# A three-layer graph attention kernel: straight-line batch loops, and the last layer's one-hot matrix made by one comparison

## What was changed

In all layers the batch loops of every engine are written out, so that counts in waits and addresses are constants. The bf16 edge-to-node numbers are loaded straight into the buffer of the comparison, which then works in place, with waits on the loading queue in place of VectorE's. The index of a gather is read from the table of all indices. The banks of the sums go round over the batches without a restart. In layer 3 there are three banks of sums, one VectorE comparison a batch makes the fp32 one-hot matrix, the edge term is done in six groups of one or two slots with one bank for relu and two for the destination's rows, only two batches of it are made before the loop, and the scalings are dealt out anew (VectorE 5 to 3, GpSimd 4 to 5, ScalarE 2 to 3). The node features are loaded in six parts, the start's loads are put in another order, and the zeroing of the sums stands earlier.

```diff
+FACES = ((0, 2), (2, 4), (4, 6), (6, 8), (8, 10), (10, B))
+G = len(FACES)
-OWNER = ("VAVVAVAVVVV", "VAAAAAAAAAA", "AVPVVPAVPVP")
+OWNER = ("VAVVAVAVVVV", "VAAAAAAAAAA", "AVAPVPPVPPA")
+def faces(k):
+    if k == 0:
+        late = ((6, 0), (7, 1), (8, 2), (9, 3), (10, 4), (10, 5))
+        return [(i, 2, i) for i in range(G)] + [(p, 3, i) for p, i in late]
+    return [(p, k + 3, i) for i, p in enumerate((0, 2, 4, 6, 8, 9))] if k + 3 < K else []
-        ps_sum = ([bank[i] for i in (3, 4, 5, 6)], [bank[i] for i in (3, 4, 5, 6)], [bank[i] for i in (3, 4)])
-        ps_enc = [bank[i] for i in (5, 6, 7)]
+        ps_sum = ([bank[i] for i in (3, 4, 5, 6)], [bank[i] for i in (3, 4, 5, 6)], [bank[i] for i in (3, 4, 0)])
+        ps_enc = bank[5]
+        ps_hdst = [bank[i] for i in (6, 7)]
+        def sum_bank(l, t, s):
+            return ps_sum[l][(t.k * B + s) % len(ps_sum[l])]
         def batches(eng, body):
-            loops = (K - 3) // RING
-            with eng.Fori(0, loops) as j:
-                for u in range(RING):
-                    body(Batch(j, u), K)
-            for k in range(loops * RING, K):
+            for k in range(K):
                 body(Batch(k // RING, k % RING), K - k)
...
+                dve.wait_ge(s_flag, 16 * 5)
+                ch(v.memset(sums[:, :], 0.0))
...
                 def hot(t, l=l):
-                    need(dve, "hotp", 2 * (kk - 2))
-                    need(dve, "ad", kk - 2)
-                    dve.wait_ge(s_meta[l][t.u], (t.j + 1) * (16 * META[l]))
-                    done(v.tensor_scalar(onehotT[:, t.u, :], locb[:, t.u, :], pidx[:, :], None, ALU.is_equal), "hot")
+                    dve.wait_ge(s_early[l][t.u], (t.j + 1) * (16 * EARLY[l]))
+                    done(v.tensor_scalar(onehotT[:, t.u, :], onehotT[:, t.u, :], pidx[:, :], None, ALU.is_equal), "hot")
+                def hot_sums(t):
+                    need(dve, "agg", (2 * K + t.k - 2) * B)
+                    done(v.tensor_tensor(onehot[:, t.u, :, :], lane[:, :].unsqueeze(1).to_broadcast([P, B, P]),
+                                         loc_all[:, t.k * B:(t.k + 1) * B].unsqueeze(2).to_broadcast([P, B, P]),
+                                         ALU.is_equal), "hots")
...
+                def dot(t, i):
+                    n = t.k * G + i
+                    lo, hi = FACES[i]
+                    w = (hi - lo) * D
+                    need(dve, "enc", n + 1)
+                    need(dve, "encp", n + 1)
+                    done(v.tensor_tensor(prod[:, i % 2, 0:w], prod[:, i % 2, 0:w], ps_hdst[i % 2][:, 0:w], ALU.mult),
                          "prod")
...
 # TensorE
-                    need(pe, "add", (l * K + t.k) * B + (s - nb + 1 if s >= nb else 0))
+                    need(pe, "add", i + 1 - len(ps_sum[l]))
+                def encode(t, i):
+                    n = t.k * G + i
+                    need(pe, "enc", n)
+                    lo, hi = FACES[i]
+                    for s in range(lo, hi):
+                        r = m.matmul(ps_enc[:, (s - lo) * D:(s - lo + 1) * D], attrT[:, t.u, s * P:(s + 1) * P],
+                                     edgew3[:, :], start=True, stop=True)
+                    done(r, "facep")
+                    need(pe, "prod", n - 1)
+                    for s in range(lo, hi):
+                        b = pe.snap(regs[t.u][s], min_val=0, max_val=BLOCKS - 1)
+                        for j in range(3):
+                            r = m.matmul(ps_hdst[i % 2][:, (s - lo) * D:(s - lo + 1) * D],
+                                         onehotT[:, t.u, s * P:(s + 1) * P],
+                                         hnode3[:, bass.ds(b, 1), j, :].rearrange("p a f -> p (a f)"),
+                                         start=(j == 0), stop=(j == 2))
                     done(r, "encp")
```

More of the change, by code:

```diff
@@ L57 @@
 SELF = (True, True, False)
-META = tuple(h + 4 + 3 * (not s) for h, s in zip(HEADS, SELF))
+META = tuple(h + 3 for h in HEADS)
+EARLY = (1, 1, 4)
 HOTS = ((0, 6), (6, B))
-OWNER = ("VAVVAVAVVVV", "VAAAAAAAAAA", "AVPVVPAVPVP")
+OWNER = ("VAVVAVAVVVV", "VAAAAAAAAAA", "AVAPVPPVPPA")
 OWN = tuple({e: tuple(s for s in range(B) if o[s] == e) for e in "VAP"} for o in OWNER)
@@ L64 @@
 TROW = 4
-XFIRST = 6
+XPART = 4
 PAIRS = (BLOCKS + 1) // 2
@@ L243, in gat_kernel @@
         names = (
-            "hot hotp hotT "
+            "hot hotp hotT hots "
             "ad sc1 sc2 sc3 sc "
@@ L272, in gat_kernel @@
         s_passed = {}
-        s_x = [sem(f"s_x{i}") for i in range(2)]
+        s_x = [sem(f"s_x{i}") for i in range(FULL // XPART)]
         s_pad = sem("s_pad")
         s_w = sem("s_w")
+        s_late = sem("s_late")
+        s_apad = sem("s_apad")
         s_avec = [sem(f"s_avec{l}") for l in range(3)]
@@ L283, in gat_kernel @@
         s_parts = sem("s_parts")
-        s_index = [[sem(f"s_index{l}_{u}") for u in range(RING)] for l in range(3)]
+        s_early = [[sem(f"s_early{l}_{u}") for u in range(RING)] for l in range(3)]
         s_meta = [[sem(f"s_meta{l}_{u}") for u in range(RING)] for l in range(3)]
@@ L477, in _ @@
             mark("INDEX_DONE")
+            dve.wait_ge(p_pe, 22)
+            ch(v.tensor_copy(loc_all[:, :], bank[0][:, 0:SLOTS]))
+            ch(v.tensor_copy(lane[:, :], iota[:, :]))
+            mark("LANES_DONE")
             def edge_parts():
@@ L789, in period @@
                 def period(t, left, l=l):
-                    n1, n2, n3 = t.after(1), t.after(2), t.after(3)
+                    n1, n2, n3, n4 = (t.after(i) for i in (1, 2, 3, 4))
                     rescale(t, left)
+                    if l == 2 and t.k == 0:
+                        hot(n3)
+                    plan = faces(t.k) if l == 2 else []
                     for s in range(B):
[L793 to L801, removed]
                         if left > 1:
-                            if s == AT[l]["load"]:
-                                load(n1)
                             if s == AT[l]["tops2"]:
@@ L813, in period @@
                                 mask(n1)
+                        if s + LEAD[l] in OWN[l]["V"]:
+                            mul(t, s + LEAD[l])
+                        if left > 1 and s + LEAD[l] - B in OWN[l]["V"]:
+                            mul(n1, s + LEAD[l] - B)
+                        if s == AT[l]["hot"]:
+                            if l < 2 and left > 3:
+                                hot(n3)
+                            elif l == 2 and left > 4:
+                                hot(n4)
+                        if l == 2 and left > 2 and s == AT[l]["hot"] + 1:
+                            hot_sums(n2)
+                        if left > 1 and s == AT[l]["load"]:
+                            load(n1)
+                        now = [(k, i) for p, k, i in plan if p + 1 == s]
+                        for k, i in now:
+                            dot(Batch(k // RING, k % RING), i)
                         if left > 2:
@@ L824, in period @@
                                 bias_add(i + 2 * B)
[L825 to L830, removed]
+                        for k, i in now:
+                            dot2(Batch(k // RING, k % RING), i)
+                    for p, k, i in plan:
+                        if p == B - 1:
+                            dots_of(Batch(k // RING, k % RING), i)
                 kk = l * K
@@ L841, in _, with dots_of @@
                 t0, t1, t2 = (Batch(0, k) for k in range(3))
-                for t in (t0, t1, t2):
-                    hot(t)
-                if l == 0:
[L845 to L854, removed]
+                def dots_of(t, *groups):
+                    for i in groups:
+                        dot(t, i)
+                        dot2(t, i)
+                hot(t0)
+                if l == 0:
+                    dve.wait_ge(s_flag, 16 * 5)
+                    ch(v.memset(sums[:, :], 0.0))
+                hot(t1)
+                hot(t2)
+                if l < 2:
+                    for f in (scores, tops, tops2, links, links2, finish_tops, mask):
+                        f(t0)
+                    if l == 0:
+                        edge_weights()
+                else:
+                    hot_sums(t0)
+                    dots_of(t0, *range(G))
+                    for f in (scores, tops, tops2):
+                        f(t0)
+                    dots_of(t1, 0, 1)
+                    links(t0)
+                    links2(t0)
+                    dots_of(t1, 2)
+                    finish_tops(t0)
+                    dots_of(t1, 3)
                 for s in range(LEAD[l]):
@@ L857, in _ @@
                         mul(t0, s)
+                if l == 2:
+                    dots_of(t1, 4, 5)
+                    hot_sums(t1)
                 scores(t1)
                 tops(t1)
[L861 to L865, removed]
+                if l:
+                    dve.wait_ge(p_pool, 23 if l == 1 else 24)
                 load(t0)
@@ L936, in _, with early @@
                 H = HEADS[l]
```

(135 more changed lines are left out.)

234 lines of the change are left out of this document (106 added, 128 removed).

## What the kernel has to compute

```python
# layers 1 (4 heads) and 2 (1 head)
xW = (x @ W).reshape(n, heads, out_ch)
e = leaky_relu(alpha_s[src] + alpha_d[dst], 0.2)
w = exp(e - segment_max(e, dst)[dst]);  alpha = w / segment_sum(w, dst)[dst]
out = segment_sum(xW[src] * alpha[:, :, None], dst) + bias
# layer 3 (8 heads of 32)
enc = relu(edge_attr @ edge_W.T + edge_b).reshape(-1, 8, 32)
alpha = sum(h_src * a_src) + sum(h_dst * a_dst) + sum(enc * h_dst, -1)
```

## The kernel as it stood

| what | value |
|---|---|
| time, median of 3 | 2442.32 us (2439.75 to 2443.36) |
| the profiled execution's time, its span | 2431.28 us, 2429.4 us |
| busy over the span: TensorE, VectorE, ScalarE, GpSimd | 72%, 76%, 42%, 63% |
| 200 to 600 us, in layer 1: TensorE, VectorE, ScalarE, GpSimd busy | 310.6, 334.1, 165.3, 300.5 us |
| 780 to 1200 us, in layer 2: the same | 311.8, 266.7, 193.5, 319.1 us |
| 1600 to 2200 us, in layer 3: the same | 461.7, 493.3, 255.3, 343.5 us |
| granted TensorE clock in the last of these | 0.79 of full speed |
| zeroing of the sums in the first layer's start, on the chain of waits | 5.57 us at 123 us |

### One profiled run, no edit

How to read it: one execution, slowest core, us unless ns; L and a number is a source line. 1 busy time by engine, 2 the same in 40 slices (tenths; PEclk the granted TensorE clock), 3 DMA queues, 4 the chain that set the end, 5 groups by cost and what they waited for, 6 DMA issues and landing times.

```text
span 2429.4 us, 49749 instructions
## 1 busy us (share of the span) xinstructions
PE 1753.2 (72%) x8878; PEld 1055.8 (43%) x8879; DVE 1844.4 (76%) x5643; ACT 1018.6 (42%) x3430; POOL 1535.4 (63%) x1675
## 2 busy tenths in 40 slices
PE   4368777778765677777787667778777777787783
PEld 3245444444433354444454433444444444444441
DVE  5478888888896566666666766888888888888888
ACT  2233444344424354454454443444444444444444
POOL 2567777777745777777777474565555555655553
PEclk9578888888868788888887776788787787888876
DMA  5644444444612444544446122333333333333321
GB/s 153 150 129 133 139 139 143 137 136 138 192 35 72 131 131 131 137 131 132 136 131 175 57 71 79 86 107 92 91 103 86 104 89 94 107 88 97 102 69 54
DMA packets 145430, 273.39 MB, mean 113 GB/s; under 512 B 55607, under 2 KB 80306, under 8 KB 145289
## 3 DMA queue, kind: packets, MB, share of 16 engines
q0 software_dynamic: 64704, 182.91, 27.6%
q1 hardware_dynamic: 77452, 86.16, 11.8%
q10 hardware_dynamic: 3158, 3.20, 0.4%
HBM read 255.35 MB, written 17.20 MB: 112 GB/s over the span
## 4 chain that ended last, share of the span: by engine, by line
PE 30%; DVE 27%; issue 19%; POOL 9%; DVEq 6%; ACT 4%; DMA 4%; SPq 2%; POOLq 0%; ACTq 0%
PE bank L1485 15%; POOL rows L1128 7%; DVE sums L766 5%; PE bank L1499 5%; PE bank L1419 3%; DVE prod L772 3%; DVE dots L778 3%; DVE rows L755 3%; DVEq L787 3%; PE bank L1496 2%; DMA rows<-table,index 2%; DVEq L766 1%; ACT rows L1273 1%; DVE adsum L639 1%; DVE onehotT L629 1%
## 5 line engine op out<-in xcount | busy, mean ns | idle before, releaser
L1128 POOL DMA_INDIRECT rows<-table,index x1221 | 1190.4, 975 | 636.6 <-PE bank L1485 321.6
L1485 PE MATMUL bank<-rows,onehot 128*128 128x264 f32 (+1 forms) x2640 | 1015.6, 492 | 198.2 <-DVE sums L766 143.6
L766 DVE TENSOR_TENSOR sums<-sums,bank 128x264 f32 (+1 forms) x1320 | 552.6, 419 | 190.8 <-PE bank L1485 139.2
L1485 PEld LDWEIGHTS bank<-rows,onehot 128*128 128x128 f32 x2640 | 510.1, 230 | 380.3 <-DVE sums L766 207.2
L1273 ACT ACTIVATE rows<-rows,wgt 128x33 f32<-128x33 f32 (+2 forms) x1520 | 443.9, 369 | 0.2
L1280 ACT ACTIVATE prod<-bank 128x256 f32<-128x256 f32 x440 | 168.3, 383 | 408.3 <-PE bank L1499 406.9
L1228 ACT CAST onehot<-bank 128x768 f32<-128x768 bf16 x240 | 178.0, 743 | 331.5 <-PE bank L1419 328.6
L1499 PE MATMUL bank<-late,onehotT 128*128 x1320 | 259.8, 314 | 0.0
L755 DVE TENSOR_TENSOR rows<-rows,wgt 128x260 f32<-128x260 f32 (+2 forms) x560 | 240.1, 429 | 3.6 <-ACT wgt L1266 3.6
L772 DVE TENSOR_TENSOR prod<-prod,bank 128x256 f32<-128x256 f32 x440 | 182.5, 415 | 46.6 <-ACT prod L1280 43.7
L1419 PE MATMUL bank<-identb,onehotT 128*128 128x128 bf16 x1320 | 160.0, 278 | 37.3 <-DVE onehotT L629 30.5
(11 more groups left out here) (196 smaller groups left out, 1937.7 us busy)
## 6 DMA issues: line engine op xcount, KB each, us to landing
locb<-loc_d SPq DMA_DIRECT2D x120, 352.0 KB
rows<-table,index POOLq DMA_INDIRECT x1221
flags<-flags_d SPq DMA_DIRECT2D x520, 27.5 KB
table<-rows SPq DMA_DIRECT2D x25, 136.0 KB, 1.7
table<-rows SPq DMA_DIRECT2D x25, 134.0 KB, 2.4
late<-table SPq DMA_DIRECT2D x1, 3300.0 KB, 18.0
table<-rows SPq DMA_DIRECT2D x25, 129.5 KB, 2.0
late<-table SPq DMA_DIRECT2D x1, 3212.5 KB, 18.3
```

What stands on the lines that cost most here:

```text
L766: done(v.tensor_tensor(a, a, ps_sum[l][s % len(ps_sum[l])][:, 0:VV], ALU.add), "add")
L1128: g.indirect_dma_start(out=rows[:, t.u, s, 0:ROW[l]], out_offset=None, in_=table[l], in_offset=bass.IndirectOffsetOnAxis(ap=index[:, t.u, ...
L1485: done(m.matmul(ps_sum[l][s % nb][:, 0:VV], onehot[:, t.u, s, :], rows[:, t.u, s, 0:VV], start=True, stop=True), "agg")
```

## Forecast, written ahead of the run

It took VectorE to lead in layer 3 and GpSimd's gathers to pace layers 1 and 2; 80 + 12 + 24 + 8 = 124 us less gave 2318 us, set at 2325 for new waits, range 2270 to 2395.

## On the chip

Change in run time: -3.1%.

| kernel | median us (lowest to highest) | ratio to before, 95% interval |
|---|---|---|
| before | 2441.03 (2437.94 to 2443.36) | |
| after | 2364.91 (2363.17 to 2365.98) | 0.9688 (0.9671 to 0.9705) |

A forecast was written before the change was run, and what follows sets the result against it.

The forecast's parts named there:

- Layer 3's loop: Third layer's batch loop: 1.6 us a batch net plus less waiting, 2.0 us over 40 batches, 80 us less.
- The work on VectorE: Layer 3, a batch: products and reductions 1.4 us less, two scalings 0.9 less, new comparison 1.6 more.
- The place of the comparison: Layer 3: new VectorE comparison of 1408 elements costs between 1.1 and 2.3 us a batch, taken as 1.6.
- The loops: Layer 3: VectorE's jump back goes, 2.7 us every third batch, 0.9 us a batch.
- That the transposes and casts lie mostly beside the path: Layer 3: the eleven transposes and two casts that go are mostly beside the path; no size given.
- A little less waiting at three banks: Layer 3: slightly less waiting with three banks takes the net 1.6 us a batch to 2.0.
- 12 us at the start of layer 3: Start of layer 3: the third batch's products move out of it, 12 us less.
- 24 us in layers 1 and 2: First two layers, paced by GpSimd's gathers: unrolling and loosened bank order give 0.3 us a batch, 24 us in both.
- 8 us at the start: Kernel start: reordered loads and earlier zeroing of the sums give 8 us.
- The way to the other side: Whole kernel: code-fetch stalls 1 us a batch, relu bank 1.5, comparison 2.3, giving 2460 us; slower had chance 0.06.

The follow-up runs named there:

- the old scalings: The changed kernel with layer 3's scalings dealt out as before the change (VectorE 5, GpSimd 4, ScalarE 2 of 11 slots): 2376.68 us, ratio 0.9761.

## Afterwards

### Why the prediction was right in its direction and too large in its size

The forecast was 2325 us (2270 to 2395), faster; the kernel took 2364.91 us instead of 2441.03. **The main cause of the gain is the writing out of the loops: done alone in the kernel before, it gave 69 us (2372.13 us). The rest of the change nets almost nothing, because its VectorE comparison took back 80 us: with TensorE's transposes and ScalarE's casts put back in the changed kernel, it took 2284.68 us, 85 less than the kernel before with its loops written out.** The 69 and the 80 are each measured by one run (ratios to before 0.9710, and 0.9361 against 0.9688); the 85 is the difference of two kernels that differ in much. The time lies in the range in part by luck: two terms that the forecast left out have opposite signs.

- **Layer 3's loop: 80 us forecast, 25 came (39 batches, 891.7 to 866.7 us). This term failed**, in three parts.
  - *The work on VectorE, forecast 0.7 us a batch less (products and reductions 1.4 and scalings 0.9 less, comparison 1.6 more).* It stayed 19.1 us. The sizes were wrong: by the forecast's own two rows (88 elements 327 ns, 256 elements 414) an operation's fixed share is 0.28 us, which makes 2.8 for the ten operations saved and 1.0 for the comparison, not 1.4 and 1.1. Durations mislead too, as short operations overlap: products and reductions of one slot, 0.41 us long, start 0.33 to 0.34 us apart, and those of two slots, 0.68 us long, 0.60. So fusing five pairs of products and five of reductions saves 0.07 us a pair, 0.7 a batch, and two scalings, at 0.34 us, 0.7. The comparison holds VectorE 1.54 us. By these starts, an estimate, the net is 0.1 us more. With the comparison gone VectorE was busy 17.6 us a batch.
  - *The place of the comparison, priced at its own length.* It stands ahead of the scores for which TensorE waits. TensorE stood 3.7 us a batch for them (1.7 before), and behind the gap its granted clock was 0.50, so that the sum product took 1.09 us instead of 0.68. With the comparison moved behind the scores and nothing else changed, the wait was 2.2 us, the granted clock 0.87 instead of 0.81, and the time 2307.97 us: by the ratios 51 of its 80 us are its place. How these 51 us divide between the wait and the clock stays open.
  - *The loops, forecast 0.9 us a batch for the jump back, every third batch 2.7 us.* The jump was priced about right: batches with one took 24.8 us, those without 22.3, so 0.8 a batch. But writing the loops out took 54 us out of layer 3's 39 batches, 1.4 us a batch, and 28 of them beside the jumps, spread over all batches (22.3 us without a jump before, 21.7 written out). The forecast put nothing down for these. VectorE executed 23 register operations a batch instead of 44; that this is the reason is not tested by itself. At the jump TensorE stood up to 4 us, but its granted clock was at 0.50 already when it stopped, at all eleven jumps, so the clock's fall is not the jump's. The Trainium skill, page "Runtime: NRT & Kernel Launch", section "Instruction fetch mechanics", says that a taken branch whose target is not in the two pages held forces a fetch before execution goes on; the 2.7 us at each jump are in line with it, though no run here measures a fetch. The page "TensorE: Matmul & The Clock Gate" of the Trainium skill, Part 1, says that the throttled state is the default and activity releases it; the trace of the changed kernel agrees, with 1.00 before the gap at the scores, a fall inside it and 0.50 behind.
- **That the transposes and casts lie mostly beside the path: the runs agree.** With them back and the comparison gone the kernel was 80 us shorter.
- **A little less waiting at three banks: nothing measured.** With two banks the kernel took 2363.34 us. TensorE reached the scores earlier with three and stood there longer.
- **12 us at the start of layer 3: right.** With the third batch's products ahead of the loop again the kernel took 9 us more by the ratios; the trace has 17.3 us less ahead of the first batch and 4.4 of them given back in it (29.9 us instead of 25.5).
- **24 us in layers 1 and 2: the pace was named rightly, GpSimd's gathers, and the size was wrong.** The traces' 39-batch stretches give +4.2 and -4.6 us; the loops alone gave 8.8 and none. A gather starts at best 1.25 us behind the last (0.95 busy, 0.30 between), so 39 batches of 11 take at least 536 us, and they took 563.9 and 546.1 before: there were at most 28 and 10 us to win, if every gather ran at its best. In layer 1 the change made gathers longer, 1008 ns instead of 985, which over 440 of them is 10 us, and its first batch took 7.5 us more.
- **8 us at the start: 19.9 came, and 7.5 were given back.** The edge list is read ahead of the node features (the blocks of the slots were formed from 37.7 us on, not 46.0). The edge features are split ahead of the gathers, which begin at 77.8 us and not 85.8, and the sums are zeroed at 84.5 us, beside the gathers, not at 123.2. But a one-hot load in the first batch, queued behind the writes of the edge features, landed only at 123.7 us. The chain of waits of after:

```profile
84.47 5.57 DVE sums L886
...
119.18 4.50 DMA onehotT<-loc_d
```

- **The way to the other side did not come.** The forecast's case for a slower kernel was that straight code stalls the engines and the one relu bank holds them up. The loops written out made layer 3 54 us shorter and layers 1 and 2 at most 0.5 us longer, and from 1600 to 2200 us of the changed kernel TensorE has no wait for the relu bank; ScalarE's relu waited 4.2 us for a product buffer to come free.

### What to carry to other kernels

Price a long operation by who waits for what stands behind it: two slots later the same comparison cost 51 us less. A wait of TensorE that stands in every batch can cost more than its length: behind the 4.0 us one here the clock was at its lower level. Price a loop by comparing the batches with a jump and those without: here half of what writing it out gave was no cost of the jump. Take VectorE's cost from start to start, not from durations, before fusing short operations. Before loosening a wait ask what a paced engine has left between its own instructions.

### What was not expected of the hardware

**Gathers stand behind VectorE's comparison.** GpSimd's timeline in the kernel after (the comparison ran from 1786.78 for 1.61 us):

```profile
1785.62 1.02 POOL L1173 DMA_INDIRECT rows<-table,index_all  x1 [0.30 <-PE bank L1559]
1786.95 2.27 POOL L1173 DMA_INDIRECT rows<-table,index_all  x1 [0.30 <-issue]
1789.52 0.94 POOL L1173 DMA_INDIRECT rows<-table,index_all  x1 [0.30 <-issue]
```

All 27 gathers that overlap a comparison from 1600 to 2200 us began in it, 0.16 to 0.87 us behind its start, and lasted 2.27 to 1.56 us; start and length add up to 2.43 to 2.44 us behind the comparison's start every time, that is 0.8 us behind its end. The other 269 took 0.98 us on average. With the comparison behind the scores, gathers that had begun 0.15 to 0.70 us ahead of it took 0.94 to 1.00 us; with the old scalings, ten that had begun 0.24 to 0.51 us ahead of it still took 2.7 to 2.9 us, so which part of a gather is held stays open. In layer 3 GpSimd has idle time, and the two-bank kernel, whose stretched gathers were mostly 1.43 us and not 2.27, took the same time, so this cost nothing that shows. The Trainium skill, page "SBUF — State Buffer", section "SBUF: two separate sides", says that a VectorE operation with two inputs in SBUF and a GpSimd operation that reads SBUF exclude each other for a whole instruction. The gathers that began inside the comparison agree; the ten that had begun ahead of it and were held all the same do not fit the page's rule that the first to start keeps the ports. The same page of the Trainium skill, section "Who interferes with whom", infers that such an operation does not hold up the making of descriptors; here the gathers, whose index lies in SBUF, were held, and the measurement decides.
